# Identity products in short TensorE pauses, a shorter variance chain at the seams, and a reordered end of the angular attention

### What is the reference?

```python
x = x + _layernorm(_L0_attn_ref(_layernorm(x), ...))   # n=0 windowed attention, one global query
x = x + _layernorm(_L0_ffn_ref(_layernorm(x), ...))    # n=1 ternary weights, gelu
x = x + _layernorm(_L1_attn_ref(_layernorm(x), ...))   # n=2 state space scan
x = x + _layernorm(_L1_ffn_ref(_layernorm(x), ...))    # n=3 rwkv channel mix
x = x + _layernorm(_L2_attn_ref(_layernorm(x), ...))   # n=4 distance attention
x = x + _layernorm(_L2_ffn_ref(_layernorm(x), ...))    # n=5 rwkv channel mix
x = x + _layernorm(_L3_attn_ref(_layernorm(x), ...))   # n=6 angular attention
x = x + _layernorm(_L3_ffn_ref(_layernorm(x), ...))    # n=7 spiking
```

```python
q, k = tanh(query @ W_Q) * PI/4, tanh(query @ W_K) * PI/4
cos_KV, sin_KV = cumsum(cos(k) * V), cumsum(sin(k) * V)
heads = cos(q) * cos_KV + sin(q) * sin_KV
denom = cos(q) * cumsum(cos(k)) + sin(q) * cumsum(sin(k)) + EPS
out = einsum(W_O, heads / denom)
```

### What does the change do?

It has these parts:

- Identity products (`keep_warm`) at nine more places: in n=0, 1, 2 (three), 3 and 5 (one place in the code they share) and 4 (three), and more of them at the seam into n=3.
- `next_variance`: five one-column or two-column GpSimd operations become five two-column ones, the first of them ahead of the wait for the covariances. The separate semaphore for the negated means goes.
- The load of the Exp table moves from the start of n=4 to the end of n=3, and in n=3 and n=5 ScalarE activates the second half's keys before it centres the first half.
- In n=6 the intermediate values of the denominators are kept in PSUM instead of SBUF, ScalarE takes the angles of the first half earlier, and TensorE turns heads before the last running sums; the copies and waits of turned heads and projections follow that order.

```diff
@@ -20,7 +20,7 @@
 EPS = 1e-5
 
 
-WARM_SEAM = {1: (3, 2, 3, 1, 1), 3: (3, 0, 1, 0, 0), 5: (3, 2, 3, 0, 0)}
+WARM_SEAM = {1: (3, 2, 3, 1, 1), 3: (3, 1, 3, 0, 0), 5: (3, 2, 3, 0, 0)}
 
 
 COPIES_AHEAD = (0, None, 2, 4, 8, 10, 14, 16)
@@ -66,7 +66,6 @@
         self.rstd_ready = [self.sem(f"{side}_rstd_ready") for side in ("y", "x")]
         self.half_ready = self.sem("half_ready")
         self.cov_ready = self.sem("cov_ready")
-        self.minus_ready = self.sem("minus_ready")
         self.grow_step = self.sem("grow_step")
         self.centred_ready = self.sem("centred_ready")
         self.mean_moved = self.sem("mean_moved")
@@ -114,8 +113,7 @@
 
         eng.wait_ge(self.norm_step, moments)
         part = slice(2 * h, 2 * h + 2)
-        self.nc.vector.tensor_scalar(self.minus_mean[:, part], self.moments[0][:, part, 0], -1.0, None,
-                                     ALU.mult).then_inc(self.minus_ready, 1)
+        self.nc.vector.tensor_scalar(self.minus_mean[:, part], self.moments[0][:, part, 0], -1.0, None, ALU.mult)
 
     def covariances(self, n, h, source):
 
@@ -133,17 +131,18 @@
 
     def next_variance(self, eng, n, h):
 
-        gp, part, base = self.nc.gpsimd, slice(2 * h, 2 * h + 2), n * HALVES + h
-        eng.wait_ge(self.rstd_ready[0], base + 1)
-        eng.wait_ge(self.cov_ready, 3 * base + 3)
-        for t in tiles_of(h):
-            gp.tensor_scalar(self.grown[:, t:t + 1], self.moments[0][:, t, 1:2], self.rstd[0][:, t:t + 1],
-                             self.cross[:, t:t + 1], ALU.mult, ALU.add).then_inc(self.grow_step, 1)
-        for t in tiles_of(h):
-            eng.wait_ge(self.grow_step, n * TT + t + 1)
-            gp.tensor_scalar(self.x_var[:, t:t + 1], self.grown[:, t:t + 1], self.rstd[0][:, t:t + 1],
-                             self.x_var[:, t:t + 1], ALU.mult, ALU.add).then_inc(self.x_var_ready, 1)
-        eng.wait_ge(self.x_var_ready, 2 * base + 3)
+        gp, part, steps = self.nc.gpsimd, slice(2 * h, 2 * h + 2), 3 * (n * HALVES + h)
+        r, grown = self.rstd[0][:, part], self.grown[:, part]
+        eng.wait_ge(self.rstd_ready[0], n * HALVES + h + 1)
+        gp.tensor_tensor(grown, r, self.moments[0][:, part, 1], ALU.mult).then_inc(self.grow_step, 1)
+        eng.wait_ge(self.cov_ready, 3 * (n * HALVES + h) + 3)
+        eng.wait_ge(self.grow_step, steps + 1)
+        gp.tensor_tensor(grown, grown, self.cross[:, part], ALU.add).then_inc(self.grow_step, 1)
+        eng.wait_ge(self.grow_step, steps + 2)
+        gp.tensor_tensor(grown, grown, r, ALU.mult).then_inc(self.grow_step, 1)
+        eng.wait_ge(self.grow_step, steps + 3)
+        gp.tensor_tensor(self.x_var[:, part], self.x_var[:, part], grown, ALU.add).then_inc(self.x_var_ready, 1)
+        eng.wait_ge(self.x_var_ready, n * HALVES + h + 2)
         gp.tensor_scalar(self.var[1][:, part], self.x_var[:, part], EPS, None,
                          ALU.max).then_inc(self.var_ready[1], 1)
 
@@ -155,7 +154,7 @@
 
     def centre_on_scalar(self, eng, n, h, source, in_psum=True):
 
-        eng.wait_ge(self.minus_ready, n * HALVES + h + 1)
+        eng.wait_ge(self.var_ready[0], n * HALVES + h + 1)
         for t in tiles_of(h):
             if in_psum:
                 eng.wait_ge(self.cov_ready, 3 * (n * HALVES + h) + t % 2 + 1)
@@ -225,8 +224,8 @@
     def seam_moments(self, eng, n, h, source, made):
 
         moments = self.aggregate(eng, 0, h, self.statistics(0, h, source, made))
+        self.minus_means(eng, h, moments)
         self.variance(eng, 0, h, moments)
-        self.minus_means(eng, h, moments)
 
     def open_seam(self, eng, n, h, source, made):
 
@@ -776,6 +775,7 @@
                     mm = te.matmul(psG4[:, f * H0:(f + 1) * H0], w["Wv"][:, c, f * P:(f + 1) * P],
                                    gx[:, c, :], start=c == 0, stop=c == EC - 1)
             mm.then_inc(gc_psum, 1)
+            core.keep_warm(3, 4)
             eng.wait_ge(ctxT_ready, EC)
             eng.wait_ge(gc_steps, 3)
             eng.wait_ge(core.Wo_loaded, 16)
@@ -919,6 +919,7 @@
                         mm.then_inc(o_psum, 1)
 
             core.turn(eng, n, 0)
+            core.keep_warm(4, 4)
             eng.wait_ge(core.tern.ready, 2)
             eng.wait_ge(core.tern.const_ready, 6)
             for k in range(STEPS):
@@ -1568,8 +1569,10 @@
 
             core.turn(eng, n, 0)
             eng.wait_ge(w["sem"], w["count"])
+            core.keep_warm(2, 4)
             first_rows(0)
             core.turn(eng, n, 1)
+            core.keep_warm(2, 0)
             first_rows(1)
             turn_steps()
             rows("B", 0, 2 * INNER)
@@ -1587,6 +1590,7 @@
                 if L in between:
                     between[L]()
 
+            core.keep_warm(4, 1)
             eng.wait_ge(b_ready, 2 * LEVELS)
             eng.wait_ge(placed_late, 2 * (LEVELS - MASKED))
             for q in range(TT - 1):
@@ -1741,9 +1745,12 @@
             activate_keys(0)
             share_out(1)
             activate_gates(0)
+            activate_keys(1)
             core.centre_on_scalar(eng, n, 0, y_tile, in_psum=False)
-            activate_keys(1)
             activate_gates(1)
+            if n == 3:
+
+                core.preload(eng, ACT.Exp)
             core.norm_x_on_scalar(eng, n + 1, 0)
 
         @block.tensor
@@ -1778,6 +1785,7 @@
                     mm.then_inc(o_psum, 1)
 
             core.turn(eng, n, 0)
+            core.keep_warm(4, 2)
             eng.wait_ge(w["sem"], w["count"])
             keys(0)
             gates(0)
@@ -1998,7 +2006,6 @@
                     h = head(f, par, k)
                     sc.activation(v, v, ACT.Exp, scale=decay[:, h:h + 1]).then_inc(exp_ready, 1)
 
-            core.preload(eng, ACT.Exp)
             core.copy_turned(eng, n, 0)
             core.centre_on_scalar(eng, n - 1, 1, last_y, in_psum=False)
             core.norm_x_on_scalar(eng, n, 1)
@@ -2133,6 +2140,7 @@
             query_norms(0)
             eng.wait_ge(const, 3)
             dots(0)
+            core.keep_warm(3, 1)
             key_norms(0)
             norms(0)
             project(1, 1, 1)
@@ -2147,7 +2155,10 @@
             after("KN1")
             values(1)
             scores(3)
+            after("V0")
+            core.keep_warm(4, 0)
             scores(4)
+            core.keep_warm(5, 0)
             after("V1")
             scores(5)
             context(0, (3,))
@@ -2192,10 +2203,7 @@
         th = s.sb("th", [P, TT, 2 * H3])
         trig = s.sb("trig", [P, 2, TT, 2 * H3])
         cos, sin = trig[:, 0, :, :], trig[:, 1, :, :]
-        d1 = s.sb("d1", [P, TT, H3])
-        d2 = s.sb("d2", [P, TT, H3])
-        d3 = s.sb("d3", [P, TT, H3])
-        d4 = s.sb("d4", [P, TT, H3])
+        first_part = s.sb("den_first", [P, TT, H3])
         cos_q = s.sb("cos_q", [P, TT, H3])
         sin_q = s.sb("sin_q", [P, TT, H3])
         kv = [s.sb(f"kv{j}", [P, 2, HALF]) for j in range(2)]
@@ -2282,14 +2290,16 @@
                 eng.wait_ge(den_psum, h + 1)
                 half = slice(2 * h, 2 * h + 2)
                 sums = psQ[h][:, 128:128 + 4 * H3].rearrange("p (t j) -> p t j", t=2)
+                second_part, total, guarded, inverse = (psQ[h][:, 256 + 2 * H3 * k:256 + 2 * H3 * (k + 1)].rearrange(
+                    "p (t j) -> p t j", t=2) for k in range(4))
                 steps = [
-                    lambda: ve.tensor_tensor(d1[:, half, :], sums[:, :, 0:H3], cos[:, half, 0:H3], ALU.mult),
-                    lambda: ve.tensor_tensor(d2[:, half, :], sums[:, :, H3:2 * H3], sin[:, half, 0:H3], ALU.mult),
-                    lambda: ve.tensor_tensor(d3[:, half, :], d1[:, half, :], d2[:, half, :], ALU.add),
-                    lambda: ve.tensor_scalar_add(d4[:, half, :], d3[:, half, :], 1e-6),
-                    lambda: ve.reciprocal(d1[:, half, :], d4[:, half, :]),
-                    lambda: ve.tensor_tensor(cos_q[:, half, :], cos[:, half, 0:H3], d1[:, half, :], ALU.mult),
-                    lambda: ve.tensor_tensor(sin_q[:, half, :], sin[:, half, 0:H3], d1[:, half, :], ALU.mult),
+                    lambda: ve.tensor_tensor(first_part[:, half, :], sums[:, :, 0:H3], cos[:, half, 0:H3], ALU.mult),
+                    lambda: ve.tensor_tensor(second_part, sums[:, :, H3:2 * H3], sin[:, half, 0:H3], ALU.mult),
+                    lambda: ve.tensor_tensor(total, first_part[:, half, :], second_part, ALU.add),
+                    lambda: ve.tensor_scalar_add(guarded, total, 1e-6),
+                    lambda: ve.reciprocal(inverse, guarded),
+                    lambda: ve.tensor_tensor(cos_q[:, half, :], cos[:, half, 0:H3], inverse, ALU.mult),
+                    lambda: ve.tensor_tensor(sin_q[:, half, :], sin[:, half, 0:H3], inverse, ALU.mult),
                 ]
                 for k, step in enumerate(steps):
                     if k:
@@ -2365,24 +2375,29 @@
                     eng.wait_ge(cum_ready, m - 3)
```

(41 more changed lines are left out.)

### What did one profiled run look like?

The page is one execution under the profiler, slowest core; times in us unless marked ns, Lnnn a source line. Parts: engine busy times, 40 slices in busy tenths (PEclk is TensorE's granted clock), DMA queues, the critical chain, the costliest instruction groups (busy, mean ns, idle before and its releaser), DMA issues.

```text
span 367.7 us, 5918 instructions; the slowest of 8 cores (361.7 to 367.7 us)
## 1 busy us (share of the span) xinstructions
PE 310.1 (84%) x2262; PEld 230.2 (63%) x2262; DVE 227.3 (62%) x538; ACT 167.0 (45%) x320; POOL 137.0 (37%) x177
## 2 busy tenths in 40 slices
PE   2799889899999998979598868768789968999990
PEld 2477679775477798758365513446547636878780
DVE  5388744839779886664626869552749882240347
ACT  1364267639351255045633573945557221246430
POOL 2300330570964458060630022442335976045011
PEclk9899678989999999987989969996989996999996
DMA  6610029020000000005020000002542000000001
GB/s 181 181 50 4 0 84 254 7 88 0 0 4 2 0 2 4 2 1 137 1 86 2 0 2 0 2 1 67 188 139 91 2 0 1 2 0 0 2 14 43
DMA packets 13888, 15.08 MB, mean 41 GB/s; under 512 B 3490, under 2 KB 12708, under 8 KB 13604
## 3 DMA queue, kind: packets, MB, share of 16 engines
q1 hardware_dynamic: 12704, 14.41, 13.1%
q10 hardware_dynamic: 1156, 0.29, 0.4%
HBM read 14.17 MB, written 0.52 MB: 40 GB/s over the span
## 4 chain that ended last, share of the span: by engine, by line
PE 49%; POOL 14%; DVE 12%; issue 11%; ACT 10%; DMA 2%; ACTq 1%; POOLq 0%; DVEq 0%
POOL l_Bt L1361 4%; PE bank L1064 4%; PE bank L2450 4%; PE bank L2404 3%; PE bank L1072 3%; ACT l_wts L1989 3%; POOL l_tot L1348 2%; PE bank L283 2%; PE bank L2043 2%; PE bank L2111 2%; DMA arena<-l_bo_dram 2%; PE bank L1757 2%; PE bank L900 2%; PE bank L2084 2%; POOL grown L140 2%
## 5 line engine op out<-in xcount | busy, mean ns | idle before, releaser
L248 POOL TENSOR_TENSOR y_rstd<-y_var,minus_half 128x2 f32<-128x2 f32 x14 | 10.9, 778 | 101.2 <-DVE y_var L110 101.2
L1882 DVE TENSOR_SCALAR l_wts<-bank,l_k_norm 128x384 f32<-128x384 f32 (+2 forms) x64 | 30.2, 543 | 8.5 <-PE bank L2096 8.5
L1532 PEld LDWEIGHTS bank<-l_Ct,l_Bt 64*128 64x128 f32 x448 | 25.7, 188 | 4.2 <-issue 2.4
L1532 PE MATMUL bank<-l_Ct,l_Bt 64*128 64x64 f32 x448 | 26.7, 273 | 0.0
L1943 POOL TENSOR_SCALAR_AFFINE_SELECT l_wts<-l_wts 128x512 f32<-128x512 f32 (+1 forms) x12 | 9.2, 790 | 41.6 <-ACT l_wts L1989 38.6
L189 ACT ACTIVATE xn<-x,x_rstd 128x256 f32<-128x256 f32 x26 | 11.8, 500 | 23.4 <-POOL x_rstd L248 22.0
L98 DVE BATCH_NORM_STATS2 y_stats<-bank 128x6 f32<-128x256 f32 x20 | 8.1, 424 | 22.0 <-PE bank L2450 13.2
L1486 PE MATMUL bank<-xnT,arena 128*128 128x512 f32 x48 | 21.5, 596 | 0.0
L1361 POOL TENSOR_TENSOR l_Bt<-l_Bt,l_tot 128x512 f32<-128x512 f32 x12 | 13.4, 1119 | 18.6 <-PE bank L1532 18.6
L2330 POOL TENSOR_TENSOR l_kv_lo<-l_kv,l_kv_hi 128x1024 fp32r<-128x1024 f32 x7 | 16.6, 2372 | 9.4 <-ACT l_kv_hi L2366 9.4
L1262 DVE TENSOR_TENSOR l_Ct<-l_Ct,l_tot 128x512 f32<-128x512 f32 x12 | 15.9, 1322 | 5.6 <-issue 4.8
(11 more groups left out here) (284 smaller groups left out, 822.9 us busy)
## 6 DMA issues: line engine op xcount, KB each, us to landing
arena<-l_W_dram SPq DMA_DIRECT2D x4, 1024.0 KB, 8.4
arena<-l_W_in_dram SPq DMA_DIRECT2D x1, 2056.0 KB, 11.7
arena<-l_W_V_dram SPq DMA_DIRECT2D x1, 1024.0 KB, 6.7
arena<-l_W_O_dram SPq DMA_DIRECT2D x1, 1024.0 KB, 8.5
arena<-l_Wq_dram SPq DMA_DIRECT2D x2, 256.0 KB, 2.8
arena<-l_Wk_dram SPq DMA_DIRECT2D x2, 256.0 KB, 3.5
arena<-l_Wv_dram SPq DMA_DIRECT2D x2, 256.0 KB, 4.2
arena<-l_Wo_dram SPq DMA_DIRECT2D x2, 256.0 KB, 6.2
```

The source lines that it names most:

```text
L1532: mm = te.matmul(level_banks[i % 3][b][:, to:to + DS], Bt[r, p, q * P:(q + 1) * P], late[r], start=True, stop=True, skip_group_check=True)
L1882: ins = ve.tensor_scalar(wts[:, (2 * f + par) % GROUPS, k, cols(t)], core.bank[score_bank[m]][:, T_COL[t][0] - first:T_COL[t][0] - first + ...
```

### How fast was the old version?

| what | us |
|---|---|
| time, median of 3 runs | 371.17 (368.88 to 371.37) |
| time of the profiled execution | 369.44 |
| span of the profiled execution, slowest core | 367.7 (cores 361.7 to 367.7) |
| PE busy | 310.1 (84%) |
| DVE busy | 227.3 (62%) |
| ACT busy | 167.0 (45%) |
| POOL busy | 137.0 (37%) |

### What did the forecast say?

The prediction took single chains, not one full engine, to bound the kernel around the change. Its terms, -4 - 4 - 4.5 - 1 = -13.5 us, led from 371.2 to about 357.5 us, range 350 to 364.

### Did it help?

The edit saved 4.9% of the run time.

The changed kernel takes 351.8 us (median of 5 runs, the fastest 348.81), the kernel before 368.88 us (5 runs, 365.89 to 371.37). The ratio is 0.9512, with a 95% interval of 0.9427 to 0.9597: 18.0 us faster, between 14.9 and 21.1. Runs in which one die ran at a clearly lower clock (here one of the changed kernel, at 386.37 us) are left out of every ratio but not of the medians, and gains in us follow the ratios. The span of the slowest core in the profiled execution fell from 367.7 to 350.1 us; the median core's fell from 363.75 to 345.75 us.

The account below looks back on a forecast made before the run.

Parts of the forecast that it names:

- Single chains, no full engine: Around the change, single chains set the kernel's time; TensorE waits 1 to 3 us for a neighbour, then runs at 1.2 GHz.
- The identity products, minus 5 us and 1 us back: Added products in TensorE's pauses prevent half of eight clock dips, minus 5 us; standing ahead of ready work costs 1 us.
- The seams, minus 4 us by 0.6 us each: At seven seams GpSimd's chain from cross terms to maximum falls to about 1.3 us: 0.6 us less each, minus 4 us.
- The slow small operations of VectorE: In the angular attention, two operations slowed to 1.18 and 1.94 us by GpSimd's 2.39 us operation take 0.2 us in PSUM.
- The angular attention, minus 4.5 us: GpSimd's late subtraction starts some 2.8 us earlier; turning heads ahead of the last running sum hides about 2 us: minus 4.5.
- The table load, minus 1 us: The 1.28 us table load moves off the chain between sublayers 3 and 4: minus 1 us.
- The strongest way to the other side: Clock falls despite 38 added products, which cost 6 us ahead of ready work; changed waits give nothing: 377 us (slower: 0.03).

### Why was the prediction right, and which terms were mis-sized?

The forecast was 357.5 us, 13.5 us less, in a range of 350 to 364 us; measured were 351.8 us and, against the kernel before in the same runs, 18.0 us less. The main cause of the outcome is not one thing but three that add up. Run one at a time on the kernel before, the shorter variance chain at the seams gave 5.5 us (ratio 0.9852), the changes of the angular attention 6.2 us (0.9832), and the identity products 5.4 us (0.9855). Their sum is 17.1 of the 18.0 us, though each is known only to 2 or 3 us. With everything but the products the kernel took 355.33 us against 369.36, ratio 0.9623. That the forecast was 4.5 us short, and no more, is in part luck: two errors cancelled in the term of the products, and gains of the clock that were in no term made the others larger.

- **Single chains, no full engine: right.** TensorE's busy time went only from 310.1 to 307.4 us, with 76 more instructions in it, while the span of the slowest core lost 17.6 us.
- **The identity products, minus 5 us and 1 us back: near, but through two errors.** The prediction read eight dips off the clock line in 40 slices and put the time at the lower clock at some 25 us, of which at most 12 could come back. The line has seven slices below 0.8, one of them the end of the span, and the median core has 2 x 0.072 x 363.75 = 52 us of it. The slices hide it, since a dip of 4 us in a slice of 9.2 us still reads 0.8. The prediction also took half of the recovered time as gain. Measured: the products alone cut the 52 us to 20 us and gave 5.4 us, about 0.2 us for each us. So the two errors cancelled by luck: forecast was some 12 us of lower clock taken away at about 0.4 us each, and 32 us at 0.2 us came. Where the rest went was not measured stretch by stretch; TensorE at the lower clock in a stretch that another engine ends would cost nothing. The ten instructions that the prediction priced at 1.49 us were five products, so each of the 38 added ones costs twice what it had read. The rule in "TensorE: Matmul & The Clock Gate" of the Trainium skill (section "What's actually happening") is that activity releases the throttle, and that the idle state is the slow one. The traces agree as far as this: with four identity products of 1.16 us in all in the pause ahead of the transposes that end the scan, these took 1.50 us on all sixteen cores of the two kernels that have them. Without them a pause of 1.24 us did not decide it: in one execution of one kernel the twelve transposes took 1.50 us on five cores and 2.24 to 2.79 us on three. Nor were products always needed: with everything but the products the first products of n=1 ran at the full clock on all eight cores, where the clock fell on five before.
- **The seams, minus 4 us by 0.6 us each: mis-sized.** At the seam after n=4 the chain went from 2.08 to 1.30 us, so 0.78 us. The prediction had the new 1.3 us right, but took the old chain as the sum of its operations, 1.92 us, without the gaps between them. At the seam after n=1, with the seams changed alone, the first half's chain went from 2.57 us (67.49 to 70.06) to 1.19 us (65.09 to 66.28), since there a pair of one-column operations had taken 1.50 us in place of 0.82; but only 0.75 us of the 1.38 us reached TensorE (20.2 or 20.3 us against 19.5 from n=1's first product to n=2's, on cores whose clock did not fall), as VectorE was not free to take up the root until 0.48 us later. The whole term measured 5.5 us (3.6 to 7.3), with the clock in it both ways: in the traces the median core gained about 2.1 us in n=1, where the clock fell on three cores in place of five, and lost 1.5 us at the end of the scan, where it fell on all eight in place of none.
- **The slow small operations of VectorE: the mechanism was right.** The prediction said that they take 1.18 and 1.94 us because a GpSimd operation of 2.39 us runs beside them, and would take 0.2 us in PSUM. That operation stands beside the second alone; the first ended with another one, of 1.26 us (293.18 and 293.14 us). They took 0.20 and 0.19 us, with GpSimd still at work. "SBUF — State Buffer" of the Trainium skill, section "Who interferes with whom", says that a VectorE instruction with two SBUF inputs contends with a GpSimd instruction that reads SBUF, and one with at most one such input, outside the two-port modes, doesn't. By that rule, the trace agrees: the multiply by the inverse had both inputs in SBUF at 1.94 us and ended with GpSimd's operation, and with the inverse in PSUM took 0.19 us. The addition that took 1.18 us had one SBUF input, and whether it ran in a two-port mode no run here shows.
- **The angular attention, minus 4.5 us: the term that was furthest off.** Its stretch got 7.4 us shorter in the trace. The prediction added 2.8 us for the earlier subtraction and about 2 us for turning heads ahead of the last running sum. With the denominators in PSUM alone the stretch lost 4.3 us, with the new order of the heads alone 5.0 us. Counted from the two cores on which the clock did not fall there before, it was 2.8 us for the denominators, as the prediction had it, 3.5 us for the order, and 5.9 us for both. So the step that failed is in two pieces. The wait of the output products behind the last running sum was undersized (3.2 us, not 2). And a term was left out: the last two running sums ran in part at the lower clock on six of eight cores, eight products taking 3.6 us in place of about 2. That went with either part, each of which shortened the pause of about 2.5 us ahead of the last but one sum (to 0.7 and 1.33 us); in the changed kernel the pause is gone.
- **The table load, minus 1 us: in keeping with the traces, not tested alone.** The stretch from n=2's last output to n=4's first projection is 1.05 us shorter with the seams alone and 2.3 us shorter with everything but the products, and the cores agree (21.1 to 21.8 us and 20.2 to 20.7 us). The difference of 1.25 us is the size of the load (1.28 us), which stood on the chain of the slowest core before and is absent from it after; the order of the keys changed in the same stretch.

The strongest way to the other side was that the added products delay ready work while the clock falls anyway. In n=0 the clock was down in spite of three added products. The first output product behind them came 0.2 us later on the median core of the changed kernel, but 0.35 us earlier with the products alone, so no cost can be told from the noise.

### What carries over to other kernels?

Count the time at the lower clock from windows or from the mean clock, not from wide slices, and then expect back only the part that a later engine waits for: here about 0.2 us for each us. Where several short edits sit on different pieces of one serial chain, their gains add up, but two edits that shorten the same pause share what its clock costs. Compare stretches core by core before giving a gain to an edit: a stretch that no edit touched differed by up to 3 us between the cores of one execution. A tiny VectorE operation that takes over 1 us and ends with a GpSimd one was held up by it here; with its inputs or one of them in PSUM it took 0.2 us.

### What did the runs show of the hardware?

- A pause of 1.24 us between the same products was followed by the lower clock on some cores and not on others, within one execution of one kernel: twelve transposes took 1.50 us on five cores and 2.24 to 2.79 us on three. So an edit's gain can be hidden or doubled in a stretch that it doesn't touch. With four identity products in the pause the transposes took 1.50 us on sixteen cores of sixteen.
- A GpSimd `tensor_tensor` on two columns takes mostly 0.19 to 0.25 us (up to 0.49 us), a pair of one-column `tensor_scalar` with two pointer operands 0.65 to 1.50 us, and the power mostly 0.70 us (up to 1.24 us).
- GpSimd holds VectorE up in operations of only 32 columns: 1.94 us for one that takes 0.19 us otherwise.
